# Fused two-layer attention and expert kernel: the position-biased scores of layer 1 in four 32-row groups of TensorE, and a new order of layer 1 on four engines

### What is the reference?

```python
def layer1_attention(query, key, value, mask, Wq, Wk, Wv, Wo):   # 16 query heads, 4 key heads, dh = 16
    Q = (query @ Wq).reshape(b, 256, 4, 4, 16) / sqrt(16)
    K = (key @ Wk).reshape(b, 64, 4, 16)
    V = (value @ Wv).reshape(b, 64, 4, 16)
    scores = einsum('bqghd,bkgd->bghqk', Q, K) + slope[head] * (k - q)
    scores = where(mask, scores, neg)
    w = softmax(scores, axis=-1)
    return einsum('bghqk,bkgd->bqghd', w, V).reshape(b, 256, 256) @ Wo
x = x + layer1_attention(norm(x), ctx, ...)
h = norm(x)
probs = softmax(h @ router_gate.T); the best 2 of 8 experts, weights divided by their sum
x = x + sum over the 2 experts of weight * (silu(h @ gate_e) * (h @ up_e)) @ down_e
```

### What was edited?

The scores of a batch row are now made at one place in the turn, in one call. The head dimension of two heads fills 32 rows of TensorE, and four such groups of rows hold eight heads. So each of the four groups takes 32 rows of qT as weights and streams 128 key columns (two heads by 64 keys) instead of 512, and writes to a PSUM bank of its own. That is 16 fp32 matmuls of 128 columns in place of four of 512, and eight bf16 matmuls of 256 columns with 7 rows for bias and mask in place of four of 512; consecutive matmuls go to different groups. The bias and mask rows therefore stand at four places of SBUF (partitions 0, 32, 64, 96), and the block form of the keys is half as wide, in two buffers, written by one GpSimd instruction per batch row instead of two.

The softmax units keep their size (128 partitions by 512), but a unit is now two heads of each half for all 256 queries. Banks are assigned anew: the scores use banks 4, 1, 3 and 2, and the transposes banks 3 and 0. The values product and output projection move from bank 4 to bank 0. The copy of hT to hT1 moves from VectorE to ScalarE (`d1_hT`). The lists of the four engines are ordered anew: scores of batch row n - 3, transposes of n - 4 (the first unit in turn n - 3), the last `d1_down` of a batch row in the next turn, and `c1_l` at the end of a turn instead of at its beginning. On ScalarE the four exponentials of a batch row now stand as one, then two together, then one. The number of turns stays.

The diff has, left out here, the lists of ScalarE, VectorE and GpSimd, the layout of the bias table on the host side and the loads of the masks and of bias_q at four places.

```diff
@@ -37,8 +37,8 @@
 NOT_KEPT = -8192.0
 ROUND = 12582912.0
 
-SOFT_BANK = (1, 3, 1, 1)
-SCORE_BANK = (2, 0, 2, 3)
+SOFT_BANK = (3, 0, 0, 0)
+SCORE_BANK = (4, 1, 3, 2)
 
 
 C_ID, C_TRI, C_E48 = 0, 128, 256
@@ -85,7 +85,7 @@
     slope = (np.float32(2.0 ** (-8.0 / HEADS)) ** np.arange(1, HEADS + 1, dtype=np.float32)).astype(np.float32)
     key = slope[:, None] * np.arange(CTX, dtype=np.float32)
     query = np.repeat(-slope[:, None], CTX, 1)
-    rows = np.stack(thirds(key) + thirds(query)).reshape(6, HEADS * CTX)
+    rows = np.stack(thirds(key) + thirds(query)).reshape(6, KC, 4, 2 * CTX).transpose(2, 0, 1, 3).reshape(4, 6, 4 * CTX)
     left = np.ones((7, SEQ), rows.dtype)
     left[4:] = np.arange(SEQ)
     return left, rows
@@ -271,12 +271,14 @@
         late_parts = weight_parts[E1 - 2:E1]
         early_parts = weight_parts[:E1 - 2] + weight_parts[E1:]
         gate1 = sb("gate1", [P, KC, E1])
-        bias_k = early[:, 0:BATCH * HEADS * CTX // 2].bitcast(BF16)[0:7].rearrange("p (b c) -> p b c", b=BATCH)
-        bias_q = sb("bias_q", [7, SEQ], BF16)
+        bias_k = [early[:, 0:BATCH * 4 * CTX // 2].bitcast(BF16)[32 * g:32 * g + 7].rearrange("p (b c) -> p b c", b=BATCH)
+                  for g in range(4)]
+        bias_q = sb("bias_q", [P, SEQ], BF16)
         mask_u = sb("mask_u", [1, BATCH * CTX], U8)
-        mask_b = sb("mask_b", [1, BATCH, 1, CTX], BF16)
-        k1_blk = sb("k1_blk", [P, KC, 8, CTX])
-        tables = k1_blk[:].rearrange("p m h c -> p (m h c)").bitcast(BF16)
+        mask_b = sb("mask_b", [1, BATCH, 4, CTX], BF16)
+        k1_all = sb("k1_all", [P, 4, KC, 2, CTX])
+        k1_blk = [k1_all[:, n] for n in range(2)]
+        tables = k1_all[:].rearrange("p n m a c -> p (n m a c)").bitcast(BF16)
         iota_low = tables[:, 0:CAP * TOPK].rearrange("p (c k) -> p c k", c=CAP)
         iota_high = tables[:, CAP * TOPK:(CAP + NEW) * TOPK].rearrange("p (e k) -> p e k", e=NEW)
         great = sb("great", [P, 4, 8])
...
@@ -407,8 +410,9 @@
             sp.wait_ge(S["pv_mm"], 2 * BATCH)
             for h in range(TURN):
                 load_w0(1, h)
-            sp.dma_start(bias_k[1:7], t["bias_k"][:, None, :].broadcast_to([6, BATCH, HEADS * CTX]))\
-                .then_inc(S["bias1_in"], 16)
+            for g in range(4):
+                sp.dma_start(bias_k[g][1:7], t["bias_k"][g][:, None, :].broadcast_to([6, BATCH, 4 * CTX]))\
+                    .then_inc(S["bias1_in"], 16)
             for i in range(2, QG // TURN):
                 for h in range(TURN):
                     load_w0(i, h)
@@ -599,12 +603,12 @@
                 pool.tensor_tensor(x, x, x_add[:, ST * (b % HALF):ST * (b % HALF) + ST, :], ALU.add)\
                     .then_inc(S["x2_set"], 1)
 
-            def a1_keys(b, m):
-
-                at_least(pool, S["s1_mm"], 4 * b)
+            def a1_keys(b):
+
+                at_least(pool, S["s1_mm"], 4 * b - 4)
                 src = kT[1].rearrange("p m (b c) -> p m b c", c=CTX)
-                pool.tensor_tensor(k1_blk[:, m], src[:, m, b, None, :].broadcast_to([P, 8, CTX]),
-                                   cst[:, C_HEAD8:C_HEAD8 + 8, None].broadcast_to([P, 8, CTX]), ALU.mult)\
+                pool.tensor_tensor(k1_blk[b % 2], src[:, :, b, None, :].broadcast_to([P, KC, 2, CTX]),
+                                   cst[:, None, C_HEAD2:C_HEAD2 + 2, None].broadcast_to([P, KC, 2, CTX]), ALU.mult)\
                     .then_inc(S["k1_set"], 1)
 
             def a1_rstd(b):
...
@@ -852,7 +851,7 @@
             def b1_attT(b):
                 at_least(act, S["pv_mm"], ST * BATCH + b + 1)
                 at_least(act, S["o_mm"], BATCH + b)
-                act.activation(attT[:].rearrange("p k s -> p (k s)"), banks[4][:, :], ACT.Copy)\
+                act.activation(attT[:].rearrange("p k s -> p (k s)"), banks[0][:, :], ACT.Copy)\
                     .then_inc(S["attT_set"], 1)
 
             def c1_hT(b):
@@ -861,6 +860,12 @@
                 at_least(act, S["hT1_set"], b)
                 act.activation(hTr[:].rearrange("p k s -> p (k s)"), banks[0][:, :], ACT.Copy).then_inc(S["hTr_set"], 1)
 
+            def d1_hT(b):
+                at_least(act, S["hTr_set"], b + 1)
+                at_least(act, S["gu1_mm"], E1 * b)
+                at_least(act, S["hT1_set"], b)
+                act.activation(hT1[:].bitcast(F32R), hTr[:], ACT.Copy).then_inc(S["hT1h_set"], 1)
+
             def c1_exp(b):
                 at_least(act, S["gap_set"], b + 1)
                 act.activation(egap[:], gap[:], ACT.Exp).then_inc(S["egap_set"], 1)
...
@@ -1240,8 +1249,7 @@
 
             def a1_T(b):
                 at_least(pe, S["hs_set"], BATCH + b + 1)
-                at_least(pe, S["q_set"], 2 * BATCH + b)
-                at_least(pe, S["x3_set"], b - 2)
+                at_least(pe, S["sub_set"], 4 * b - 3)
                 for j in range(ST):
                     for k in range(KC):
                         mm = pe.transpose(banks[4][:, SEQ * k + P * j:SEQ * k + P * j + P], hs[:, j, P * k:P * k + P], ident)
@@ -1255,47 +1263,46 @@
                                        start=k == 0, stop=k == KC - 1)
                 mm.then_inc(S["q_mm"], 1)
 
-            def b1_s(b, u):
-
-                j, m = u // KC, u % KC
-                if u == 0:
-                    at_least(pe, S["q_set"], 2 * BATCH + b + 1)
-                    at_least(pe, S["k1_set"], KC * b + KC)
-                    at_least(pe, S["sub_set"], 4 * b - 1)
-                elif u == 1:
-                    at_least(pe, S["sub_set"], 4 * b - 2)
-                    at_least(pe, S["logit1_set"], b - 2)
-                elif u == 2:
-                    at_least(pe, S["sub_set"], 4 * b + 1)
-                else:
-                    at_least(pe, S["softT_set"], 4 * b - 2)
-                o = banks[SCORE_BANK[u]][:, :]
-                pe.matmul(o, qT[:, m, P * j:P * j + P], k1_blk[:, m].rearrange("p h c -> p (h c)"), start=True,
-                          stop=False)
-                pe.matmul(o, bias_q[:, P * j:P * j + P], bias_k[:, b, 512 * m:512 * m + 512], start=False, stop=True)\
-                    .then_inc(S["s1_mm"], 1)
+            def b1_s(b):
+
+                at_least(pe, S["q_set"], 2 * BATCH + b + 1)
+                at_least(pe, S["k1_set"], b + 1)
+                at_least(pe, S["sub_set"], 4 * b)
+                at_least(pe, S["softT_set"], 4 * b - 3)
+                for n in range(ST * KC):
+                    j, m = n // KC, n % KC
+                    for g in range(4):
+                        rows = slice(32 * g, 32 * g + 32)
+                        pe.matmul(banks[SCORE_BANK[g]][:, P * n:P * n + P], qT[rows, m, P * j:P * j + P],
+                                  k1_blk[b % 2][rows, m].rearrange("p a c -> p (a c)"), start=n == 0, stop=False,
+                                  skip_group_check=True)
+                for j in range(ST):
+                    for g in range(4):
+                        mm = pe.matmul(banks[SCORE_BANK[g]][:, SEQ * j:SEQ * j + SEQ],
+                                       bias_q[32 * g:32 * g + 7, P * j:P * j + P], bias_k[g][:, b, :], start=False,
+                                       stop=j == ST - 1, skip_group_check=True)
+                        if j == ST - 1:
+                            mm.then_inc(S["s1_mm"], 1)
 
             def b1_T(b, u):
 
                 at_least(pe, S["norm_set"], 4 * b + u + 1)
                 if u == 0:
-                    at_least(pe, S["softT_set"], 4 * b)
+                    at_least(pe, S["sub_set"], 4 * b + 3)
                 elif u == 1:
-                    at_least(pe, S["sub_set"], 4 * b + 4)
+                    at_least(pe, S["logit1_set"], b)
                 else:
-                    at_least(pe, S["softT_set"], 4 * b + (1 if u == 2 else 3))
+                    at_least(pe, S["softT_set"], 4 * b + u)
                 for r in range(4):
                     mm = pe.transpose(banks[SOFT_BANK[u]][:, P * r:P * r + P], soft[:, u, P * r:P * r + P], ident)
                 mm.then_inc(S["soft_T"], 1)
 
             def b1_pv(b):
                 at_least(pe, S["softT_set"], 4 * b + 4)
-                at_least(pe, S["q_set"], 2 * BATCH + min(b + 3, BATCH))
-                at_least(pe, S["x3_set"], b)
-                probs = softT.rearrange("p (j m) (g s) -> p m g j s", j=ST, g=4)
+                probs = softT.rearrange("p g (j m s) -> p m g j s", j=ST, m=KC)
                 for r in range(PAIRS):
                     m, g = r // 4, r % 4
-                    mm = pe.matmul(banks[4][32 * g:32 * g + 32, SEQ * m:SEQ * m + SEQ],
+                    mm = pe.matmul(banks[0][32 * g:32 * g + 32, SEQ * m:SEQ * m + SEQ],
                                    v_blk[1][:, b, r].rearrange("p a d -> p (a d)"), probs[:, m, g], start=True, stop=True)
                 mm.then_inc(S["pv_mm"], 1)
 
@@ -1303,14 +1310,12 @@
                 at_least(pe, S["attT_set"], BATCH + b + 1)
                 for j in range(ST):
```

(298 more changed lines are left out.)

91 lines of the change are left out of this document (2 added, 89 removed).

### Where does the old version spend its time?

How to read it: one execution, slowest core, us unless ns; L and a number is a source line. 1 busy time by engine, 2 the same in 40 slices (tenths; PEclk the granted TensorE clock), 3 DMA queues, 4 the chain that set the end, 5 groups by cost and what they waited for, 6 DMA issues and landing times.

```text
span 593.9 us, 10633 instructions
## 1 busy us (share of the span) xinstructions
PE 499.5 (84%) x3378; PEld 397.0 (67%) x3378; DVE 391.5 (66%) x1187; ACT 234.5 (39%) x494; POOL 323.3 (54%) x387
## 2 busy tenths in 40 slices
PE   5999999986888665676543899999999999999994
PEld 2767678765767554565341446888887979798893
DVE  2669999988734111212268698888888877886663
ACT  1256545522112111111210255666666666764341
POOL 5478766632076677777776485454545353342421
PEclk8899999977589667767975999999999999999998
DMA  6226941111238677656444430000000000000000
GB/s 207 71 85 216 311 145 55 43 40 42 86 80 235 136 178 190 161 139 149 74 48 69 141 108 1 1 2 19 2 19 2 20 0 19 2 19 19 1 19 18
DMA packets 34585, 47.09 MB, mean 79 GB/s; under 512 B 6830, under 2 KB 28342, under 8 KB 34534
## 3 DMA queue, kind: packets, MB, share of 16 engines
q1 hardware_dynamic: 25446, 35.58, 19.0%
q0 software_dynamic: 7680, 10.33, 10.3%
q10 hardware_dynamic: 1408, 0.55, 0.3%
HBM read 32.51 MB, written 13.92 MB: 78 GB/s over the span
## 4 chain that ended last, share of the span: by engine, by line
PE 53%; DVE 14%; DMA 14%; issue 10%; POOL 6%; ACT 2%; SPq 1%; POOLq 0%; DVEq 0%; ACTq 0%
PE bank L98 8%; PE bank L100 7%; PE bank L99 7%; PE bank L1273 5%; DMA sum_scratch<-x_all,give 5%; DMA sum_scratch<-y_a,give 4%; POOL sum_scratch L568 2%; PE bank L1254 2%; PE bank L1288 2%; PE bank L1306 2%; DMA gate<-in_gate 2%; PE bank L1275 2%; PE bank L1203 2%; PE bank L948 2%; PE bank L1103 2%
## 5 line engine op out<-in xcount | busy, mean ns | idle before, releaser
L627 POOL TENSOR_TENSOR act_low<-act,act_high 128x256 fp32r<-128x256 f32 x64 | 47.1, 736 | 103.1 <-ACT act_high L876 99.0
L98 PE MATMUL bank<-hT,gu_all_cut 128*128 128x256 f32 x256 | 75.0, 293 | 0.4 <-DVE act L1921 0.4
L99 PE MATMUL bank<-hT_low,gu_all_cut 128*128 128x256 f32 x256 | 71.8, 281 | 0.0
L1933 DVE SCALAR_TENSOR_TENSOR delta<-bank,share_c,delta 128x256 f32<-128x256 f32 x112 | 49.0, 479 | 33.6 <-PE bank L100 33.3
L100 PE MATMUL bank<-hT,late_cut 128*128 128x256 f32 x192 | 53.7, 280 | 0.0
L98 PEld LDWEIGHTS bank<-hT,gu_all_cut 128*128 128x128 f32 x256 | 48.2, 188 | 1.9 <-issue 1.1
L99 PEld LDWEIGHTS bank<-hT_low,gu_all_cut 128*128 128x128 f32 x256 | 48.2, 188 | 0.2
L617 POOL TENSOR_TENSOR prob<-prob,rden 128x512 f32<-128x512 f32 x32 | 33.9, 1063 | 18.4 <-DVE rden L1843 18.4
L871 ACT ACTIVATE silu<-bank 128x256 f32<-128x256 f32 x64 | 23.7, 380 | 50.7 <-PE bank L100 50.3
L98 PE MATMUL bank<-down_all_cut,act_high 128*128 128x256 f32 x128 | 38.7, 302 | 5.0 <-DVE delta L1933 4.6
L1203 PE MATMUL bank<-xbT,late 128*96 128x96 f32 x256 | 35.8, 324 | 7.5 <-DVE xbT L1757 6.8
(11 more groups left out here) (243 smaller groups left out, 1422.9 us busy)
## 6 DMA issues: line engine op xcount, KB each, us to landing
late<-in_gu SPq DMA_DIRECT2D x8, 768.0 KB, 5.0
late<-in_down SPq DMA_DIRECT2D x8, 384.0 KB, 5.2
x_all<-in_gu SPq DMA_DIRECT2D x4, 768.0 KB, 5.5
sum_scratch<-zrow SPq DMA_DIRECT2D x18, 128.0 KB, 1.9
x_all<-in_x SPq DMA_DIRECT2D x8, 256.0 KB, 2.8
sum_scratch<-x_all SPq DMA_DIRECT2D x8, 256.0 KB, 2.2
rows_scratch<-h_rows SPq DMA_DIRECT2D x8, 256.0 KB, 2.2
gu_all<-in_gu SPq DMA_DIRECT2D x8, 256.0 KB, 6.3
```

Of the source, the lines that this page charges most:

```text
L98: pe.matmul(out, left[0].bitcast(F32R), right[0].bitcast(F32R), start=start, stop=False)
L99: pe.matmul(out, left[0].bitcast(F32R), right[1].bitcast(F32R), start=False, stop=False)
L627: pool.tensor_tensor(act1_low[e % 2][:].bitcast(F32R), act1[e % 2][:], act1_high[e % 2][:], ALU.subtract)\
L1933: ins = dve.scalar_tensor_tensor(o_rows[:, j, :], banks[7][:, D * j:D * j + D], share_c[:, j, e:e + 1], before, ALU.mult, ALU.add)
```

### What were the times without the change?

| | |
|---|---|
| median of 3 runs | 603.68 us (596.25, 603.68, 604.62) |
| the profiled execution, its own time | 595.78 us |
| its span | 593.9 us |
| mean granted TensorE clock | 0.895 of full speed |
| PE busy over the span | 499.5 us (84%) |
| DVE busy | 391.5 us (66%) |
| ACT busy | 234.5 us (39%) |
| POOL busy | 323.3 us (54%) |
| layer 1 | from about 322 us to the end |

### What happened to the run time?

Run time went down by 3.4%.

The kernel took 580.1 us (median of 4 runs, 576.62 to 582.08) where the kernel before took 602.33 us beside it (median of 4 runs). The ratio is 0.9659, with a 95% interval of 0.9611 to 0.9706. The forecast was 587 us, in a range of 574 to 601. The profiled execution has a span of 577.3 us.

What follows compares the result with a forecast made beforehand. TensorE was taken to bound layer 1's steady turns. Six turns at 2.1 us (13 us) and 3 to 4 us at the start gave together 17 us: 603.7 - 17 = 587 us, range 574 to 601.

Steps and rivals of the forecast that it cites:

- TensorE sets the pace of a turn: Steady turns of layer 1: TensorE busy for all of a 40 us stretch at full clock, VectorE for 33.5.
- What the scores cost: Scores in a layer 1 turn: 4.7 us before; 3.7 us after without overlapping loads, some 1.7 us with overlap.
- the saving of a turn: Layer 1 turn: 2.4 us saved, the mean of 1 and 3 us weighted to overlap, before 0.3 us for waits.
- The floor: Score matmuls on TensorE: loading 128 weight columns takes at least 0.10 us a record; scores 3.7 us, a turn saves 1.
- The prediction's case of overlap: Score matmuls on TensorE: loads of different groups overlap; keys and bias take some 1.7 us together, a turn saves 3.
- Waits on VectorE: Layer 1 turn: VectorE needs 25.7 us, less the moved copy, against 28; little slack, so 0.3 us given back.
- How many turns gain: Layer 1: six turns carry scores beside experts and save 6 x 2.1 = 13 us; the last turns give nothing.
- The start of layer 1: Scores of several batch rows before any expert: 3 to 4 us more saved.

### Why the forecast held, and which terms of it were wrong

**The main cause.** The kernel became faster because the score matmuls of layer 1 now run at once in four row groups of TensorE, in turns in which TensorE is the limit. In a steady turn the scores take 1.32 us (32 fp32 records in 1.10, eight bf16 records in 0.22). With the scores of before put into the otherwise new kernel they take 5.30 us and the turn 30.68 instead of 26.70 us: the difference is 3.98 us in both, and the kernel takes 611.3 us instead of 580.1. With the same new matmuls issued group by group, so that neighbours share their rows, the scores take 2.97 us, the turn 28.35, and the kernel 595.4 us. So of the 31 us between the two forms of the scores, 15 come with the order that sends neighbours to different row groups, and 16 are there without it. The new kernel was timed apart from the two others; by the ratios to the kernel before it is 17 of 34 us. In the steady turns the order costs 1.65 us each, and that is shown. The rest of its 15 to 17 us lies in the start of layer 1, 46.4 against 39.4 us, and in one turn of 29.93 us, both at a lower granted clock, and how much of it is the order's is open. Neighbours in one row group also write to the same PSUM bank there; that this costs nothing was not tested alone. The forecast was a saving of 17 us, and the medians fell by 22.2.

**TensorE sets the pace of a turn.** The prediction said so from 40.0 busy of 40 us at full clock. It held after the change (40.0 of 40). The two runs that changed the score matmuls lengthened a turn at full clock by what they added to the scores, 1.65 and 3.98 us.

**What the scores cost.** The prediction weighed two cases, 3.7 us if loading 128 weight columns is a floor of 0.10 us a record, and 1.7 us if loads of different groups overlap, and took 2.4 us as the saving of a turn. The floor does not hold: 32 records in 1.10 us are 0.034 us each, a third of it. The router product's 0.10 us a record was read from records that all use the same 128 rows, and it does not carry over to loads into different rows. The Trainium skill ("TensorE: Matmul & The Clock Gate", Part 3) says that a weight load overlaps matmuls in flight only when its row group differs. The two orders of the same matmuls agree with it, 0.034 against 0.083 us a record. But the loads are not all that overlaps: 128 streamed columns at the pace of the old key matmuls (0.86 us for 1024) would take 0.11 us, so the streams of different groups run at once too. The runs do not separate loads from streams. The prediction's case of overlap was itself 0.4 us too dear.

**A term that was left out.** The four units of before cost more than their 0.86 + 0.32 us. Behind each 7-row bias matmul the next full-row record took 0.20 us longer, wherever it belonged (0.32 for 0.12 at an expert's record, 1.06 for 0.86 at a key record). Four such changes a turn became one. The Trainium skill ("TensorEngine Tiling (Array Packing)", Key Properties) says that a change of tiling mode drains TensorE; the rows agree in kind, with 0.20 us for each change from 7 rows to 128. So the scores save 4.72 - 1.32 = 3.4 us by their own lengths and three changes of 0.20 us, 4.0 us in sum; the turn became 3.94 us shorter where 2.4 was forecast.

**Waits on VectorE.** The prediction gave back 0.3 us a turn because VectorE would have little slack. None were given back. VectorE was busy for 35.06 of 40 us, and with the hT copy put back on it for 36.27, and the turn was 26.70 us both times. Busy for nine tenths was not yet the limit here: TensorE had no idle time in the stretch. Moving that copy to ScalarE was worth nothing: 578.3 us with it on VectorE, 580.1 without.

**How many turns gain.** The prediction took six turns, each with the full saving. The new kernel does have six rows of scores beside experts, but before there were only 4.75 (19 of 32 units): three and a quarter rows were done ahead of the first expert. The last three intervals between router products, which recur once a batch row, were therefore already 27.6, 24.3 and 22.5 us in the kernel before, where the new one has 26.7, 26.1 and 24.2. The turns gave 13.9 us in all. The forecast of 13 us was near by luck, because two errors met, a saving per turn that was too small and a count of turns that was too large.

**The new lists.** The prediction did not price them. With the old scores in the new lists the kernel took 611.3 us where the kernel before took 598.9 on the same chip, 2.25% longer (1.6% to 2.9%), with turns of the same length, 30.68 against 30.64 us. The lists move work from the start into the turns: 1.25 rows of scores at 4 x 1.38 = 5.5 us a row (6.9 us), one query projection with its transposes (1.73 + 0.44 us), three softmax transposes (3 x 0.44 us) and one values product (1.00 us), 11.4 us by the lengths in the chain, less one down block of six 0.12 us records that now stands behind the last router product: 10.7 us. The turns of that run took 207.45 - 197.05 = 10.4 us more. The start did not become shorter for it, 48.0 us against 46.35. TensorE was busy for less of it, 38.2 us against 42.9, but at a mean granted clock of 0.82 against 0.96, so the longer waits and the lower clock both stand there, and the run does not part them. That the lists are needed for the new scores is read from the code only: the new form wants four banks free at once, which the old lists never have. The new scores in the old lists were not tried.

**The start of layer 1.** 3 to 4 us were forecast and 6.9 came. These rows of the windows view (window, length, busy PE, PEld, DVE, ACT and POOL, granted clock, DMA) are the whole start, from the first load of layer 0's sums to the first router product, in the kernel before, the new kernel, the new kernel with the old scores, and the new kernel with its scores group by group:

```profile
322.08:368.43 46.35, 42.92 (x190) 21.41 (x188) 37.32 (x88) 18.59 (x32) 27.57 (x32) 0.96 0.30 91
325.13:364.57 39.44, 27.07 (x190) 17.23 (x189) 28.47 (x67) 12.57 (x21) 19.05 (x24) 0.85 0.35 107
322.63:370.65 48.02, 38.21 (x135) 20.03 (x134) 29.56 (x67) 13.19 (x22) 23.14 (x27) 0.82 0.29 88
320.63:367.03 46.40, 34.00 (x191) 22.90 (x190) 29.09 (x67) 13.19 (x22) 18.93 (x24) 0.76 0.30 91
```

Before, TensorE was the limit of the start too: busy for 42.9 of 46.35 us, and about 36 us of the chain of waits lie on it, 17 of them in scores. In the new kernel about 13 us of the chain lie on it, and as much on the loads of layer 0's sums. In the new lists the new form of the scores makes the start 48.0 - 39.4 = 8.6 us shorter, at nearly the same clock. The clock itself fell in the new kernel. These rows are a part of its start:

```profile
335.00:340.00 5.00, 3.39 (x49) 2.55 (x48) 2.18 (x9) 2.48 (x3) 3.47 (x6) 1.00 0.57 183
340.00:345.00 5.00, 0.63 (x4) 0.42 (x4) 4.97 (x10) 2.35 (x4) 1.01 (x2) 0.89 0.37 112
345.00:350.00 5.00, 4.53 (x14) 3.71 (x14) 4.85 (x13) 1.11 (x2) 4.34 (x5) 0.50 0.34 110
```

and these are of the kernel before:

```profile
340.00:345.00 5.00, 4.31 (x14) 1.99 (x13) 4.86 (x12) 1.71 (x3) 4.92 (x6) 1.00 0.43 126
345.00:350.00 5.00, 5.00 (x25) 2.71 (x25) 4.86 (x11) 3.20 (x6) 3.42 (x5) 1.00 0.49 148
```

Before, TensorE had scores of later rows to do while the first row's softmax ran, and kept its full clock of 2.4 GHz. Now it was busy for 0.63 of 5 us while VectorE was busy for 4.97, and in the next 5 us the granted clock was 0.50, the level of 1.2 GHz. What that cost was not measured.

### What carries over to other kernels?

Where TensorE is the limit and a product contracts over few rows, split it into row groups, give each a bank, and order the matmuls so that neighbours lie in different groups: the order came with half of what the new form of the scores gave here. Count also the changes of row shape, each of which costs the following matmul, and gather the small matmuls in one place. Before counting a saving once for each turn, count in how many turns of the old order the removed work stood, since a new order can move work out of the start into turns that have no room.

### What was not expected of the hardware?

- In the run that issued the keys group by group, bias records overtake key records that stand ahead of them in the program. In the rows below L1276 is the keys and L1281 bias and mask: three bias records start between the 29th and the 30th key record, and three more before the last two. So, by the starts that the trace gives, matmuls of one group do not wait for older ones of another. It saved next to nothing here: the eight bias records take 0.02 + 0.02 + 0.22 us of the chain, against 0.22 in the new kernel.

```profile
430.71 0.02 PE bank L1281 x3
430.74 0.09 PE bank L1276
430.83 0.02 PE bank L1281 x3
430.85 0.20 PE bank L1276 x2
```

- In the same run the granted clock fell in the middle of the steady turns, with TensorE busy for all of the 10 us before and after. At the lower clock the expert records follow each other at 0.21 us instead of 0.12, and that turn took 29.93 us where its neighbours took 28.35 and 28.34. The four other traces have no such fall between 380 and 500 us.

```profile
455.00:460.00 5.00, 5.00 (x57) 4.61 (x56) 2.94 (x12) 1.97 (x5) 1.73 (x2) 0.97 0.15 52
460.00:465.00 5.00, 5.00 (x33) 5.00 (x32) 3.31 (x11) 1.58 (x4) 0.73 (x1) 0.69 0.01 2
465.00:470.00 5.00, 5.00 (x50) 4.29 (x50) 3.22 (x8) 3.69 (x8) 2.20 (x4) 1.00 0.00 0
```

- Records of one row group that follow each other took 0.083 us each, less than the 0.11 us of a 128-column transpose over all rows (0.44 us for four), though both stream 128 fp32 columns. No run here tells why.

- The cast of hT on VectorE (128x512, rounded to fp32r) took 415 to 1198 ns in the kernel before, median 1041, and 409 to 422 ns in the new lists with the cast put back on VectorE. The instruction is the same; what stands beside it on the other engines is not. No run here isolates which of them slowed it.
